# Cross-attention, attention and expert layer on one core: token-major projection arrays, a new order in the first block, and row sums by DVE

## What was changed

The three projection arrays become token-major: [P, T, S] in place of [P, S, T]. The evictions that fill them and the two projections that read src_all go through ts_of, a view with a stride, and the second block's readers see contiguous sequences. In the first block the masks are written one bank at a time at the end of the group before, statistics run three groups ahead and normalisation two, the transpose of the reciprocals moves from f0 to f1 and behind the attention products, and some orders on ACT, DVE, POOL and PE move with it. The row sums are four DVE reductions over the exponentials, and GpSimd's tree goes. For the last group f0 holds the broadcast reciprocals and the query projection, f1 the key projection, which DVE evicts. One more x buffer is there, and the fills are six larger ones, each issued ahead of the wait for its group's normalised rows.

The diff, cut; the moves of the 16 weight transposes among the first two groups are left out:

```diff
-            k_all = sb("k_all", [P, S, T], ctx=heads)
-            q_all = sb("q_all", [P, S, T], ctx=heads)
-            src_all = sb("src_all", [P, S, T], ctx=heads)
+            k_all = sb("k_all", [P, T, S], ctx=heads)
+            q_all = sb("q_all", [P, T, S], ctx=heads)
+            src_all = sb("src_all", [P, T, S], ctx=heads)
             block_a(nc, a, sem, psum, ps_s, locals())
...
+
+        def ts_of(tensor, g):
+            return tensor[:, :, g * GB:(g + 1) * GB].rearrange("p t s -> p s t")
+
+        def rear_bank(g, last):
+            return last if g + 1 == NG else r0
 
...
+            load_c(CR)
             for g in range(NG):
-                if g + CR < NG:
-                    load_c(g + CR)
+                if g + CR + 1 < NG:
+                    load_c(g + CR + 1)
...
+                if g < 6:
+                    sp.dma_start(xs_blk[g * (XS_BLOCKS // 6):(g + 1) * (XS_BLOCKS // 6)].rearrange("n p x -> p n x"),
+                                 fill[:, :, :].rearrange("p q c -> p (q c)").unsqueeze(1).to_broadcast(
+                                     [P, XS_BLOCKS // 6, 4 * RW])).then_inc(filled, 16)
                 sp.wait_ge(src_sb, g * GB + GB)
                 sp.dma_start(res_g[g], x1[:, g % 2]).then_inc(stored[g % 2], 16)
-                sp.dma_start(xs_blk[g * (XS_BLOCKS // NG):(g + 1) * (XS_BLOCKS // NG)].rearrange("n p x -> p n x"),
-                             fill[:, :, :].rearrange("p q c -> p (q c)").unsqueeze(1).to_broadcast(
-                                 [P, XS_BLOCKS // NG, 4 * RW])).then_inc(filled, 16)
...
             def evac_rec(g):
                 act.wait_ge(rect_ps, g + 1)
+                act.wait_ge(neg_ps, min(g + 2, NG))
                 if g >= 1:
                     act.wait_ge(bc_ps, g)
-                nc.scalar.activation(rec_t[:, :], f0[0:16, 0:P], ACT.Copy).then_inc(rect_sb, 1)
+                nc.scalar.activation(rec_t[:, :], f1[0:16, P:2 * P], ACT.Copy).then_inc(rect_sb, 1)
...
                 act.wait_ge(fold_ps, 4 * g + b + 1)
                 if g >= 1:
                     act.wait_ge(pt_ps, 4 * g - 4 + b + 1)
-                    act.wait_ge(tree_sb, 6 * g - 6 + 3 * (b // 2) + 1)
+                    act.wait_ge(row_sums, 4 * g - 4 + b + 1)
                 nc.scalar.activation(ex[:, b, :], ps_s[:, b, :], ACT.Exp).then_inc(exp_sb, 1)
...
             def evac_src(g):
                 act.wait_ge(rear_ps, 3 * g + 1)
-                nc.scalar.activation(src_all[:, g * GB:(g + 1) * GB, :], r0[:, :], ACT.Copy).then_inc(rear_sb, 1)
+                nc.scalar.activation(ts_of(src_all, g), r0[:, :].rearrange("p (s t) -> p s t", s=GB), ACT.Copy).then_inc(rear_sb, 1)
...
-                nc.scalar.activation(q_all[:, g * GB:(g + 1) * GB, :], r0[:, :], ACT.Identity,
+                nc.scalar.activation(ts_of(q_all, g), rear_bank(g, f0)[:, :].rearrange("p (s t) -> p s t", s=GB), ACT.Identity,
...
-                nc.scalar.activation(k_all[:, g * GB:(g + 1) * GB, :], r0[:, :], ACT.Identity,
+                nc.scalar.activation(ts_of(k_all, g), r0[:, :].rearrange("p (s t) -> p s t", s=GB), ACT.Identity,
...
                 if mid:
-                    evac_rec(g - 1)
...
-                if mid:
                     evac_enc(g - 1)
                 if front:
                     evac_x(g + 1)
                     evac_c(g + 1)
                 if rear:
-                    evac_bq(g - 2)
+                    evac_src(g - 2)
...
+                    weights_hi(8, r0)
+                if mid:
+                    evac_rec(g - 1)
                 if head:
                     evac_neg(g)
                 if rear:
+                    evac_bq(g - 2)
+                if 2 <= g <= NG:
                     evac_bk(g - 2)
...
             def reciprocals(g):
-                dve.wait_ge(tree_sb, 6 * g + 6)
+                for b in range(GB):
+                    dve.wait_ge(exp_sb, 4 * g + b + 1)
+                    nc.vector.tensor_reduce(row_sum[:, b * NH:(b + 1) * NH],
+                                            ex[:, b, :].rearrange("p (h s) -> p h s", h=NH), AX_X, ALU.add
+                                            ).then_inc(row_sums, 1)
                 if g >= 1:
                     dve.wait_ge(rect_ps, g)
-                nc.vector.tensor_reduce(row_sum[:, :], tree[:, :, 0:16], AX_X, ALU.add).then_inc(recs_sb, 1)
-                dve.wait_ge(recs_sb, 2 * g + 1)
+                dve.wait_ge(row_sums, 4 * g + 4)
                 nc.vector.reciprocal(row_rec[:, :], row_sum[:, :]).then_inc(recs_sb, 1)
...
-                nc.vector.tensor_tensor(enc_t[:, :], r0[:, :], enc_u[:, :], ALU.mult).then_inc(enct_sb, 1)
+                nc.vector.tensor_tensor(enc_t[:, :], rear_bank(g, f0)[:, :], enc_u[:, :], ALU.mult).then_inc(enct_sb, 1)
...
+            def last_back_k():
+                dve.wait_ge(rear_ps, 3 * NG)
+                nc.vector.tensor_scalar(ts_of(k_all, NG - 1), f1[:, :].rearrange("p (s t) -> p s t", s=GB),
+                                        vec[:, V_INB + 1:V_INB + 2], None, ALU.add).then_inc(rear_sb, 1)
...
+            stats_in(1)
+            norm_x(1)
             rotate_q(0)
             rotate_k(0)
...
-            stats_in(1)
-            norm_x(1)
+            stats_in(2)
...
-                if mid:
-                    scale_enc(g - 1)
-                if front:
-                    rotate_q(g + 1)
+                if g + 2 < NG:
+                    norm_x(g + 2)
                 if g == 0:
                     weights_lo(4, r0)
                     weights_lo(5, r1)
+                if front:
+                    rotate_q(g + 1)
                 if mid:
+                    scale_enc(g - 1)
                     residual(g - 1)
-                if front:
-                    rotate_k(g + 1)
                 if g == 0:
                     weights_lo(6, r0)
                     weights_lo(7, r1)
-                if g + 2 < NG:
-                    stats_in(g + 2)
+                if front:
+                    rotate_k(g + 1)
+                if g + 3 < NG:
+                    stats_in(g + 3)
                 if mid:
                     shifts(g - 1)
                 if head:
                     reciprocals(g)
-                if g + 2 < NG:
-                    norm_x(g + 2)
+            last_back_k()
...
-            def sums(g, k):
-                rows = tree[:, 2 * k * NH:2 * (k + 1) * NH, :]
-                probs = ex[:, 2 * k:2 * k + 2, :].rearrange("p b (h s) -> p (b h) s", h=NH)
-                pool.wait_ge(exp_sb, 4 * g + 2 * k + 2)
-                if g >= 1:
-                    pool.wait_ge(recs_sb, 2 * g - 1)
-                nc.gpsimd.tensor_tensor(rows[:, :, :], probs[:, :, 0:64], probs[:, :, 64:128], ALU.add).then_inc(tree_sb, 1)
-                pool.wait_ge(tree_sb, 6 * g + 3 * k + 1)
-                nc.gpsimd.tensor_tensor(rows[:, :, 0:32], rows[:, :, 0:32], rows[:, :, 32:64], ALU.add).then_inc(tree_sb, 1)
-                pool.wait_ge(tree_sb, 6 * g + 3 * k + 2)
-                nc.gpsimd.tensor_tensor(rows[:, :, 0:16], rows[:, :, 0:16], rows[:, :, 16:32], ALU.add).then_inc(tree_sb, 1)
...
+            rstd_of_inputs(1)
+            norm_ctx(1)
...
-            rstd_of_inputs(1)
-            norm_ctx(1)
+            rstd_of_inputs(2)
...
             for g in range(NG + 1):
-                if g < NG:
-                    sums(g, 0)
+                if g + 2 < NG:
+                    norm_ctx(g + 2)
                 if g + 1 < NG:
                     rotated(g + 1)
-                if g < NG:
-                    sums(g, 1)
                 if g >= 1:
                     rstd_1(g - 1)
-                if g + 2 < NG:
-                    rstd_of_inputs(g + 2)
-                    norm_ctx(g + 2)
+                if g + 3 < NG:
+                    rstd_of_inputs(g + 3)
...
             def turn_x(g):
                 pe.wait_ge(xn_sb, GB * g + GB)
-                if g >= 2:
-                    pe.wait_ge(rect_sb, g - 1)
+                if g >= 1:
+                    pe.wait_ge(k_rdy, 3 * g)
...
+            def mask(g, b):
+                if g >= 1:
+                    pe.wait_ge(pt_sb, 4 * g - 4 + b + 1)
+                rows = slice(b * S, (b + 1) * S)
+                one = b * S + g * GB + b
+                nc.tensor.matmul(ps_s[:, b, :], ident_bf[rows, one:one + 1].to_broadcast([S, T]),
+                                 mask_bf[rows, :].unsqueeze(1).to_broadcast([S, NH, T]), start=True, stop=False,
+                                 skip_group_check=True)
+
             def scores(g):
-                if g >= 1:
-                    pe.wait_ge(pt_sb, 4 * g)
-                for b in range(GB):
-                    rows = slice(b * S, (b + 1) * S)
-                    one = b * S + g * GB + b
-                    nc.tensor.matmul(ps_s[:, b, :], ident_bf[rows, one:one + 1].to_broadcast([S, T]),
```

(113 more changed lines are left out.)

## The computation

```python
# first block: 4 heads of 32, one shared key/value head
xn = _rmsnorm(_layernorm(x), rms_scale); mn = _rmsnorm(mem_seq, rms_scale)
q = _apply_rope(einsum('BTD,NDH->BTNH', xn, q_w), q_pos) * 32 ** -0.5
k, v = einsum('BSD,cKDH->cBSKH', mn, kv_w); k = _apply_rope(k, k_pos)
masked = where(mem_mask[:, None, None, None, :], einsum('BTKGH,BSKH->BKGTS', q, k), MASK_FILL)
probs = softmax(masked)
x = x + einsum('BTNH,NHD->BTD', einsum('BKGTS,BSKH->BTKGH', probs, v), out_w)
src = _layernorm(x)
q, k, v = split(src @ in_proj_w.T + in_proj_b, 3)        # q and k still in the first block
# second block: 16 heads of 8, over the sequences
attn = softmax(einsum('sbhd,tbhd->bhst', q, k) * 8 ** -0.5)
y = _ln(src + einsum('bhst,tbhd->sbhd', attn, v) @ out_w.T + out_b)
x = x + _ln(y + moe(y))                                  # top 2 of 8 experts
```

## Baseline

| what | us |
|---|---|
| median of 3 runs | 688.76 (686.04 to 691.22) |
| the profiled execution's own time | 687.61 |
| its span | 685.8 |
| PE busy in the span | 498.1 (73%) |
| DVE busy | 290.3 (42%) |
| ACT busy | 294.7 (43%) |
| POOL busy | 266.0 (39%) |
| first copy of the second block starts at | 218.35 |

### Profiler output for the unedited kernel

How to read it: one execution, slowest core, us unless ns; L and a number is a source line. 1 busy time by engine, 2 the same in 40 slices (tenths; PEclk the granted TensorE clock), 3 DMA queues, 4 the chain that set the end, 5 groups by cost and what they waited for, 6 DMA issues and landing times.

```text
span 685.8 us, 15988 instructions
## 1 busy us (share of the span) xinstructions
PE 498.1 (73%) x6397; PEld 403.9 (59%) x6397; DVE 290.3 (42%) x1009; ACT 294.7 (43%) x495; POOL 266.0 (39%) x272
## 2 busy tenths in 40 slices
PE   3678897778854878798888878408999999994000
PEld 2557565556531656677666757307999999993000
DVE  3876655765222215424533554421222222232993
ACT  1256454444424555645545462004454544441231
POOL 1255433554201000325133244541565656565353
PEclk9899988999765769858756896557999999997555
DMA  7800996334445000111120111254567676751452
GB/s 219 240 2 27 377 371 206 119 105 157 174 173 202 5 2 2 42 56 33 34 64 17 49 53 41 63 187 121 159 195 242 195 233 194 232 164 26 145 137 61
DMA packets 67965, 87.92 MB, mean 128 GB/s; under 512 B 9165, under 2 KB 40600, under 8 KB 67892
## 3 DMA queue, kind: packets, MB, share of 16 engines
q1 hardware_dynamic: 61412, 77.93, 35.9%
q0 software_dynamic: 4992, 8.54, 3.8%
q10 hardware_dynamic: 1488, 0.43, 0.3%
HBM read 44.18 MB, written 42.94 MB: 127 GB/s over the span
## 4 chain that ended last, share of the span: by engine, by line
PE 43%; ACT 7%; issue 7%; POOL 5%; DMA 2%; DVE 2%; SPq 0%; POOLq 0%; ACTq 0%
PE bank L1770 12%; PE bank L1606 5%; ACT k_bd L1121 4%; PE bank_s L1589 3%; PE bank_s L1628 3%; POOL sorted_rows L1530 2%; PE bank L1669 2%; PE bank L1646 2%; PE bank_s L1759 2%; PE bank_s L1761 2%; PE bank_s L1760 2%; PE bank L1759 2%; PE bank_s L1747 2%; PE bank L1761 2%; PE bank L1760 2%
## 5 line engine op out<-in xcount | busy, mean ns | idle before, releaser
L1549 POOL DMA_INDIRECT expert_rows<-ex,k_bd x92 | 90.9, 988 | 83.5 <-DVE ex L1441 61.6
L1770 PE MATMUL bank<-k_bd,k_all 128*128 128x128 f32 x736 | 85.9, 275 | 0.0
L1770 PEld LDWEIGHTS bank<-k_bd,k_all 128*128 128x128 f32 x736 | 84.1, 192 | 0.1
L1530 POOL DMA_INDIRECT sorted_rows<-x_row,dest x64 | 64.5, 1008 | 32.5 <-issue 17.0
L1207 ACT ACTIVATE k_all<-bank_s,k_bd 128x512 f32<-128x512 f32 x46 | 31.7, 689 | 80.9 <-PE bank_s L1761 80.8
L1519 POOL TENSOR_TENSOR rstd<-var,neg_half 128x4 f32<-128x4 f32 x8 | 8.5, 1057 | 131.2 <-DVE var L1309 131.2
L1606 PE MATMUL bank<-wv_m,src_all 128*32 128x128 f32 x1024 | 50.3, 342 | 12.0 <-ACT v_bd L1128 6.8
L1434 DVE TENSOR_TENSOR x_lo<-bank_s,x_hi 128x512 fp32r<-128x512 f32 x23 | 15.9, 692 | 88.5 <-ACT x_hi L1199 88.5
L1606 PEld LDWEIGHTS bank<-wv_m,src_all 128*32 128x32 f32 x1024 | 41.3, 209 | 19.5 <-ACT v_bd L1128 10.9
L622 POOL TENSOR_TENSOR tree<-ex_a 128x512 f32<-128x512 f32 x16 | 20.2, 1265 | 72.7 <-ACT ex_a L311 72.7
L1274 DVE TENSOR_REDUCE neg_max<-bank_s 128x16 f32<-128x512 f32 x32 | 20.7, 706 | 62.9 <-PE bank_s L1589 62.8
(11 more groups left out here) (218 smaller groups left out, 1143.5 us busy)
## 6 DMA issues: line engine op xcount, KB each, us to landing
sorted_rows<-fill SPq DMA_DIRECT2D x8, 2376.0 KB, 9.5
wr<-wtab_r SPq DMA_DIRECT2D x23, 512.0 KB, 5.1
k_bd<-wtab_f SPq DMA_DIRECT2D x23, 322.0 KB, 5.5
k_bd<-sorted_rows SPq DMA_DIRECT2D x23, 264.0 KB, 2.8
residuals<-x SPq DMA_DIRECT2D x8, 512.0 KB, 3.0
q_all<-expert_rows SPq DMA_DIRECT2D x8, 512.0 KB, 4.1
x_t<-in_x SPq DMA_DIRECT2D x8, 256.0 KB, 3.3
c_t<-in_ctx SPq DMA_DIRECT2D x8, 256.0 KB, 7.6
```

What stands on the lines that cost most here:

```text
L1530: nc.gpsimd.indirect_dma_start(xs[:, :], bass.IndirectOffsetOnAxis(dest[:, c, k, q:q + 1], 0), x_row[:, k, c * NQ + q, :], None).then_inc( ...
L1549: nc.gpsimd.indirect_dma_start(y_all[:, :], bass.IndirectOffsetOnAxis(xt[:, j % XB, q, D:D + 1].bitcast(U32), 0), y_sb[:, j % 2, q, :], No ...
L1770: mm = nc.tensor.matmul(bank[:, q * D:(q + 1) * D], hid[:, j % 2, f, q * P:(q + 1) * P], wf[:, j % WB, f * P:(f + 1) * P], start=(f == 0 a ...
```

## Timing with the edit

New time over old: 0.9305, so faster.

The changed kernel took 647.15 us in the median of four runs (637.34 to 651.97), beside 689.99 us (686.04 to 694.09) of the kernel before: 42.8 us less. The ratio is 0.9305 with a 95% interval from 0.9154 to 0.9456; it is that of the undisturbed runs alone (642.05 us in the mean), and two of the four runs of the changed kernel (647.55 and 651.97) are not among them.

A forecast was written before the change was run, and what follows sets the result against it. No engine was taken as full in the first block: PE waits on late results, and its end runs serially; strided key copies lengthen the second. 688.8 - 10 - 11 - 10 = 658 us, 640 to 677 in 8 of 10 cases.

The forecast's parts named there:

- Second block, 10 us by the key copies: Second block: key copies reading k_all with a stride, 27 us of the chain, would halve, 13 us, of which 10 counted.
- Strided writes: 24 evictions now writing with a stride would take twice 0.69 us, +16 us, named only in the case for slower.
- the way to the other side: Group loop: strided evictions (+16 us) and DVE reductions (+22) outweigh the 31 us gain, about 696 us; slower by over 1%: 0.06.
- Group loop, 10 us: First block's loop: moving the reciprocals' transpose (13.3 us of PE waits), row sums and masks gains 10 us net.
- end of the block, 11 us: After the last group: own bank, earlier attention and paired projections save 9 us, earlier fills 2 more.
- the last fill: End of first block: landed at about 218.5 us, after the last key eviction; issuing six fills earlier saves 2 us.
- DVE's four reductions a group: First block's group loop: row sums on DVE, estimated at 0.7 us per reduction, some of which will show.
- Expert stage: The stage after the second block: forecast to stay as it was.

## Looking back

### Why the prediction was near in its total and wrong in its main step

The main cause of the gain is the layout's effect on the second block, which ran in 155.2 us instead of 197.6 (153.3 with the layout alone). Before the change two readers took single words 512 bytes apart: ScalarE's key copies and TensorE's weight loads. With the new order and the old layout the second block took 205.2 us; either reader made contiguous took 24 to 28 us out of that, and both together 50.

The forecast was 658 us (640 to 677) as 688.8 less 10 for the loop over the groups in the first block, 11 for the end of that block and 10 for the key copies of the second; 647.15 us lies in the range. That it does is in part luck, as the steps missed in opposite directions: in the profiles the first block gave 7.9 us where 21 were forecast, and the second 42.4 where 10 were.

- **Second block, 10 us by the key copies: the step that failed.** The copies did halve, from 1375 to 711 ns in the mean, but the stage fell by 42.4 us. The forecast priced the copies' own share of the chain, 27 us, and took them as the only strided readers. The 2,048 weight loads from q_all and src_all also read with that stride; they went from 184 and 201 ns in the median to 105 and 110. While they ran, instructions of other engines were stretched: a key copy to 2.04 us, an eviction of transposed probabilities, 0.6 us otherwise, to 1.35. With the keys token-major alone the kernel took 658.25 us, with the other two arrays alone 667.59, with neither 676.24. The clue stood in the profile before: a mean of 1375 ns over a median of 1176 for an instruction of one shape is a sign that something else interferes.
- **Strided writes: named as the way to the other side (+16 us), but given no place in the sum.** They came: an eviction went from 0.60 or 0.69 us to 1.03 to 1.18, a fast pass of the projections from 0.59 to 1.02. With the layout alone the first block ended 15.2 us later; within the new order the layout cost 10.8 us (199.7 to 210.5).
- **Group loop, 10 us, and end of the block, 11 us: near for the order, not for the change.** With the new order alone, the first block ended 18.7 us earlier than before. Its last copy of probabilities ended at 180.6 us instead of 187.7, so 7.2 us came from the loop, and the stretch behind it took 19.1 us instead of 30.6, so 11.5 came from the end. Some 2 of them are the gap between the last key eviction and the first key copy of the second block (2.3 us before, 0.3 with the new order), which the forecast put down to the last fill. In the whole change the layout's cost ate the loop's gain (187.5 us) and left 7.6 of the end's.
- **DVE's four reductions a group: right in size.** They take 676 ns each (0.7 was estimated), and with the new order alone the first block is faster in spite of them; what they cost there was not measured apart.
- **Expert stage: right.** 269.9 us before, 269.7 after.

Single words cost on their own: a key copy took 1.23 us with words 516 bytes apart and 0.71 us when it read them contiguous. The Trainium skill, "SBUF — State Buffer", section "Door 1: The DMA port swizzle (why `[64,N]` ≈ `[32,N]`)", says in a note that accesses which stay in one 16-byte line get full bandwidth and that each access that moves to a new line pays, so that fp32 words are reached freely only at small strides. The trace agrees in its direction for each reader and writer by itself: beside the copy, an eviction written with a stride of 128 bytes took 1.03 us instead of 0.60.

The distance of 512 bytes cost more: with 516 bytes instead, the kernel with the new order alone went from 676.24 to 655.15 us. With 512 bytes the weight loads held up other engines (the longest key copy took 2.04 us, with 516 bytes 1.32), and they were longer themselves (200 ns in the median, with 516 bytes 139); how the 21 us divide among the two is not shown. The Trainium skill, "SBUF — State Buffer", section "Who interferes with whom", says that only the port pair which VectorE shares with GpSimd causes contention, and that PE and ACT never wait on anyone. Here the traces differ from it, and they decide: with the keys alone token-major, ScalarE's copies took 1.67 us in the median beside the weight loads at 512 bytes and 0.71 otherwise. The length of the loads does not come from ScalarE or VectorE: at a granted clock of 2.4 GHz they took about 200 ns where neither of the two worked. What makes them long is not known.

What stays open is how much of the second block's gain passes through TensorE's clock. The granted clock, a mix of its two levels of 1.2 and 2.4 GHz, was 0.76 there before and 0.90 after, and PE's busy time for the same matmuls fell from 163.8 to 131.6 us. PE stood still for 33.7 us of the stage before and for 23.7 after; but with the stride of 516 bytes it stood still for 34.6 us at a clock of 0.82, so its idle time alone does not go with the clock. No run held the clock fixed, and the share is not known. The longer weight loads are not the clock alone: where the granted clock was 2.4 GHz a load of src_all took 217 ns in the median with 512 bytes, 138 with 516 and 110 contiguous. Where it was 1.2 GHz the three medians were 180, 173 and 177, next to no difference. Why a distance of 512 bytes collides was not tried further.

### What to carry to other kernels

Count all readers of an array before pricing a new layout, those of TensorE's weight loads too, and compare the median with the mean of one shape of instruction: here 1176 against 1375 ns showed that a neighbour interfered. Where single words are read 512 bytes apart, as here, one word of padding is the cheap first try: it gave 21 us with no strided write. A layout moves the cost to the side that writes, so its price belongs in the sum at what the nearest strided instruction shows, here about 0.45 us for each eviction.

### What the runs showed of the hardware

Weight loads with a stride of 512 bytes slowed instructions of other engines that ran beside them: a contiguous key copy on ScalarE took 1.67 us in the median beside them and 0.71 otherwise, and the scaling of y_hat on DVE took up to 1342 ns with them, and up to 527 with loads of contiguous words or with a stride of 516 bytes. A weight load itself went from 110 ns (runs of 32 words) to 139 (516 bytes) and 200 (512 bytes) in the median; the difference of the medians shows at a granted clock of 2.4 GHz (110, 138 and 217) and hardly at 1.2 GHz (177, 173 and 180). A moving operand read in single words 128 bytes apart took 1016 ns for 512 columns at the least, against 592 contiguous, and ScalarE's writes of that pattern 1.03 to 1.18 us against 0.60 to 0.69.
